# First FFN layer in plain fp32 on two row halves of the array, in place of two rounded parts

## What was changed

x is turned and copied once, as plain fp32, tile 0 on rows 0 to 63 and tile 1 on rows 64 to 127. Each hidden tile is one fp32 matmul of 64 rows, with the weights' copy on the same rows. The logits of two blocks come from one matmul whose weights hold the gate weights on both halves with zeros between. The splits of x on ScalarE and VectorE, the one-time splits of the weights, and the second addition for the logits go away; the gate weights come in two loads behind a memset.

```diff
-        gwr = sb("gwr", [P, 2 * NE], F32R)
+        gw2 = sb("gw2", [P, 2 * NE])
...
-        xs = [sb(f"xs{i}", [P, N], F32R) for i in range(2)]
+        xs = [sb(f"xs{i}", [P, W]) for i in range(2)]
...
-            def round_hi(k, par, half):
-
-                rows = slice(half * C, (half + 1) * C)
+            def copy_x(k, par):
+
                 act.wait_ge(x_turned, k + 1)
-                nc.scalar.activation(xs[par][rows, half * W:(half + 1) * W], pb[rows, :],
-                                     ACT.Copy).then_inc(hi_ready, 1)
+                wait(act, s_done, STEP * (k - 1))
+                nc.scalar.activation(xs[par][:, :], pb[:, :], ACT.Copy).then_inc(xs_ready, 1)
...
                     if q == 7 and has(s + 1):
-                        round_hi(s + 1, 1 - par, 0)
-                    if q == 10 and has(s + 1):
-                        round_hi(s + 1, 1 - par, 1)
+                        copy_x(s + 1, 1 - par)
...
-            def split_lo(k, par, half):
-                cols = slice(half * W, (half + 1) * W)
-                rows, others = slice(half * C, (half + 1) * C), slice((1 - half) * C, (2 - half) * C)
-                dve.wait_ge(hi_ready, 2 * k + half + 1)
-                nc.vector.tensor_tensor(xs[par][others, cols], pb[rows, :], xs[par][rows, cols].bitcast(F32),
-                                        ALU.subtract).then_inc(lo_ready, 1)
...
                 dve.wait_ge(logits_done, k + 1)
-                both = pb[:, 0:2 * T * NE].rearrange("p (t n e) -> p t n e", n=2, e=NE)
-                nc.vector.tensor_tensor(experts(part), both[:, :, 1, :], over_blocks(gbias, NE),
-                                        ALU.add).then_inc(part_ready, 1)
-
-            def add_hi_part(k):
-                dve.wait_ge(part_ready, k + 1)
-                both = pb[:, 0:2 * T * NE].rearrange("p (t n e) -> p t n e", n=2, e=NE)
-                nc.vector.tensor_tensor(experts(logit), both[:, :, 0, :], experts(part),
-                                        ALU.add).then_inc(logit_ready, 1)
+                nc.vector.tensor_tensor(experts(logit), pb[:, 0:T * NE].rearrange("p (t e) -> p t e", e=NE),
+                                        over_blocks(gbias, NE), ALU.add).then_inc(logit_ready, 1)
...
             def gate_logits(k, par):
-                pe.wait_ge(lo_ready, 2 * k + 2)
-                for b in range(T):
-                    last = nc.tensor.matmul(pb[:, 2 * b * NE:2 * (b + 1) * NE], xs[par][:, columns(b)],
-                                            gwr[:, :], start=True, stop=True)
+                pe.wait_ge(xs_ready, k + 1)
+                for j in range(TT):
+                    last = nc.tensor.matmul(pb[:, 2 * j * NE:2 * (j + 1) * NE], xs[par][:, j * P:(j + 1) * P],
+                                            gw2[:, :], start=True, stop=True)
                 last.then_inc(logits_done, 1)
...
-                if q < TILES:
-                    pe.wait_ge(lo_ready, 2 * s + q + 1)
-                nc.tensor.matmul(ps[g % SRING][:, :], w1h[:, c * P:(c + 1) * P], xs[par][:, tile_of(q)],
-                                 start=True, stop=False)
-                nc.tensor.matmul(ps[g % SRING][:, :], w1l[:, c * P:(c + 1) * P], xs[par][:, tile_of(q)],
-                                 start=False, stop=True).then_inc(s_done, 1)
+                if q == 0:
+                    pe.wait_ge(xs_ready, s + 1)
+                rows = slice(q % TILES * C, (q % TILES + 1) * C)
+                nc.tensor.matmul(ps[g % SRING][:, :], w1f[rows, c * P:(c + 1) * P], xs[par][rows, :],
+                                 start=True, stop=True).then_inc(s_done, 1)
```

More of the change, by code:

```diff
@@ L30 @@
 F32 = mybir.dt.float32
-F32R = mybir.dt.float32r
 U32 = mybir.dt.uint32
@@ L107, in tower @@
         kwv = sb("kwv", [C, 2])
-        per_row_sb = sb("per_row_sb", [P, NE + CHUNKS])
-        gw2 = per_row_sb[:, 0:NE]
-        b1s = per_row_sb[:, NE:NE + CHUNKS]
-        gwr = sb("gwr", [P, 2 * NE], F32R)
+        gw2 = sb("gw2", [P, 2 * NE])
+        b1s = sb("b1s", [P, CHUNKS])
         w1f = sb("w1f", [P, CHUNKS * P])
-        w1h = sb("w1h", [P, CHUNKS * P], F32R)
-        w1l = sb("w1l", [P, CHUNKS * P], F32R)
         w2f = sb("w2f", [P, CHUNKS * C])
@@ L163, in tower @@
         hb = [sb(f"hb{i}", [P, T * C]) for i in range(2)]
-        xs = [sb(f"xs{i}", [P, N], F32R) for i in range(2)]
-        part = sb("part", [P, T * NE])
+        xs = [sb(f"xs{i}", [P, W]) for i in range(2)]
         logit = sb("logit", [P, T * NE])
@@ L204, in tower @@
         sparse_in, b2_in = sem("sparse_in"), sem("b2_in")
-        hi_weights, ffn_weights, pos_ready, kv_weights, ones_ready, zero_ready = (
-            sem(x) for x in ("hi_weights", "ffn_weights", "pos_ready", "kv_weights", "ones_ready",
-                             "zero_ready"))
+        pos_ready, kv_weights, ones_ready, zero_ready = (
+            sem(x) for x in ("pos_ready", "kv_weights", "ones_ready", "zero_ready"))
         nb1_ready, b1d_ready, means_ready, centred, products_ready, bias_summed, out_weights = (
@@ L228, in tower @@
             sem(x) for x in ("std2_ready", "rstd2_ready", "xn_ready", "hb_ready"))
-        x_turned, hi_ready, lo_ready = sem("x_turned"), sem("hi_ready"), sem("lo_ready")
+        x_turned, xs_ready = sem("x_turned"), sem("xs_ready")
         logits_done, logit_ready, top_ready, topi_ready, topf_ready, gap_ready, egap_ready = (
@@ L235, in tower @@
                              "gates_ready"))
-        spread_ready, part_ready = sem("spread_ready"), sem("part_ready")
+        spread_ready = sem("spread_ready")
         g_turned, g_copied = sem("g_turned"), sem("g_copied")
@@ L252, in tile_of @@
             return slice(q % TILES * W, (q % TILES + 1) * W)
-        def columns(b):
-            return slice(b % 2 * W + b // 2 * P, b % 2 * W + (b // 2 + 1) * P)
         def blocks(buf):
@@ L287, in load_later_constants @@
                 sp.dma_start(kvaug[C:C + 1, :], kv_bias.unsqueeze(0)).then_inc(embed_in, 16)
-                for dst, src in ((per_row_sb, per_row), (w1f, w1), (w2f, w2)):
-                    sp.dma_start(dst[:, :], src[:, :]).then_inc(ffn_in, 16)
+                sp.wait_ge(zero_ready, 3)
+                for row in range(2):
+                    half = slice(row * C, (row + 1) * C)
+                    sp.dma_start(gw2[half, row * NE:(row + 1) * NE], per_row[half, 0:NE]).then_inc(ffn_in, 16)
+                for dst, src in ((b1s[:, :], per_row[:, NE:NE + CHUNKS]), (w1f[:, :], w1[:, :]),
+                                 (w2f[:, :], w2[:, :])):
+                    sp.dma_start(dst, src).then_inc(ffn_in, 16)
             def load(k, par):
@@ L315, in _ @@
             nc.gpsimd.memset(b2f[:, :], 0.0).then_inc(zero_ready, 1)
+            nc.gpsimd.memset(gw2[:, :], 0.0).then_inc(zero_ready, 1)
             nc.gpsimd.memset(naug[:, :, C:C + 1], 1.0).then_inc(ones_ready, 1)
             nc.gpsimd.memset(epsc[:, :], EPS).then_inc(ones_ready, 1)
-            pool.wait_ge(zero_ready, 2)
+            pool.wait_ge(zero_ready, 3)
             pool.dma_start(wt[0:C, 0:C], tok_w[:, :]).then_inc(sparse_in, 16)
@@ L321, in _ @@
             pool.dma_start(b2f[0:P:UN, :], b2[:, :]).then_inc(b2_in, 16)
[L323 to L328, removed]
             def center_tokens(k, par):
@@ L385, in step @@
             def step(s, par):
-                if s == -2:
-                    low_weights()
                 for q in range(STEP):
@@ L416, in _ @@
             nc.scalar.activation(warm[:, :], epsc[:, :], ACT.Sqrt)
[L418 to L421, removed]
             def square_heads(k):
@@ L501, in step @@
                         roots(s + 2)
-                    if q == 14 and s == -2:
-                        round_weights()
                     if q == GROUP - 1 and has(s - 1):
@@ L542, in kv_diagonals @@
                                         ALU.mult).then_inc(kv_weights, 1)
[L544 to L547, removed]
             def add_position(k, par):
@@ L766, in centre_out_weights @@
             def centre_out_weights():
-                dve.wait_ge(ffn_in, 3 * 16)
+                dve.wait_ge(ffn_in, 5 * 16)
                 dve.wait_ge(b2_in, 16)
@@ L823, in step @@
                         kv_diagonals()
-                    if q == 16 and s == -2:
-                        low_gate_weights()
                     if q == 1 and s == -1:
@@ L874, in step @@
                         scale_again(s + 1)
[L875 to L878, removed]
                     if q == 13 and has(s + 1):
@@ L881, in step @@
                     if q == 14 and has(s + 1):
-                        add_hi_part(s + 1)
                         top_values(s + 1)
@@ L1049, in step @@
                     if q == 9 and s == -1:
-                        pe.wait_ge(ffn_in, 3 * 16)
-                        pe.wait_ge(ffn_weights, 2)
+                        pe.wait_ge(ffn_in, 5 * 16)
                     if q == 14 and has(s + 1):
```

## What the kernel has to compute

```python
def _L0_ffn_ref(x, gate_w, gate_b, w1, b1, w2, b2, gamma, beta):
    B, S, H, F, E, K = (8, 1024, 64, 128, 16, 2)
    gate_logits = x @ gate_w + gate_b
    topk_vals, topk_idx = jax.lax.top_k(gate_logits, K)
    topk_w = jax.nn.softmax(topk_vals, axis=-1)
    h = jax.nn.relu(jnp.einsum('bsh,ehf->bsef', x, w1) + b1)
    expert_out = jnp.einsum('bsef,efh->bseh', h, w2) + b2
    sel = jnp.take_along_axis(expert_out, topk_idx[:, :, :, None], axis=2)
    moe = jnp.sum(topk_w[..., None] * sel, axis=2)
    y = x + moe
```

## Baseline

| | |
|---|---|
| time, median of 3 | 713.13 us |
| profiled execution, its time | 713.78 us |
| profiled execution, span | 711.9 us |
| TensorE matmul busy | 642.4 us, 90% |
| TensorE weight load busy | 352.4 us, 49% |
| VectorE busy | 577.2 us, 81% |
| ScalarE busy | 230.6 us, 32% |
| GpSimd busy | 419.4 us, 59% |
| mean granted TensorE clock | 0.974 |

### Its profile

One profiled execution on the slowest core, in us unless ns is written; L12 is line 12 of the kernel. 1 busy time (PEld: TensorE's weight loads), 2 busy tenths in 40 slices (PEclk: granted clock), 3 DMA queues, 4 the chain that ended last, 5 costly groups with the idle time before them and its releaser, 6 DMA issues. The chain is left out here.

```text
span 711.9 us, 10051 instructions
## 1 busy us (share of the span) xinstructions
PE 642.4 (90%) x3136; PEld 352.4 (49%) x3136; DVE 577.2 (81%) x1587; ACT 230.6 (32%) x420; POOL 419.4 (59%) x332
## 2 busy tenths in 40 slices
PE   2276999999999999999999999999999999999994
PEld 2263545455454545554555555545454554454451
DVE  4677888989798988979798898979889897949452
ACT  2022233333323333342324333332333333232331
POOL 2423566657566765756576565656666575657463
PEclk9858999999999999999999999999999999999998
DMA  4000000000010000100000000000000000000000
GB/s 164 15 16 0 1 1 6 26 1 29 1 31 0 31 1 0 30 1 30 1 31 0 1 31 1 29 1 30 1 13 19 0 16 1 15 1 16 1 16 15
DMA packets 5703, 11.17 MB, mean 16 GB/s; under 512 B 881, under 2 KB 1170, under 8 KB 5522
## 3 DMA queue, kind: packets, MB, share of 16 engines
q1 hardware_dynamic: 5266, 10.24, 4.4%
q10 hardware_dynamic: 288, 0.25, 0.1%
q0 software_dynamic: 96, 0.04, 0.0%
HBM read 6.33 MB, written 4.19 MB: 15 GB/s over the span
## 5 line engine op out<-in xcount | busy, mean ns | idle before, releaser
L382 POOL TENSOR_TENSOR hg<-rl,gt 128x512 f32<-128x512 f32 x192 | 248.8, 1318 | 174.2 <-ACT rl L491 174.2
L996 PE MATMUL ps<-xs,w1h 128*128 128x512 f32 x512 | 228.0, 445 | 29.1 <-DVE hg L759 27.2
L1011 PE MATMUL py<-hg,w2s 128*64 128x512 f32 x1024 | 251.8, 607 | 0.4 <-POOL hg L382 0.3
L759 DVE SCALAR_TENSOR_TENSOR hg<-ps,nb,gt 128x512 f32<-128x512 f32 x320 | 231.5, 735 | 19.2 <-PE ps L998 18.4
L998 PE MATMUL ps<-xs,w1l 128*128 128x512 f32 x512 | 203.6, 398 | 0.0
L491 ACT ACTIVATE rl<-ps,per_row_sb 128x512 f32<-128x512 f32 x192 | 124.1, 682 | 177.5 <-PE ps L998 176.2
L996 PEld LDWEIGHTS ps<-xs,w1h 128*128 128x128 f32 x512 | 96.8, 189 | 138.3 <-issue 63.3
L1011 PEld LDWEIGHTS py<-hg,w2s 128*64 128x64 f32 x1024 | 61.9, 136 | 121.8 <-issue 95.6
L998 PEld LDWEIGHTS ps<-xs,w1l 128*128 128x128 f32 x512 | 97.3, 190 | 11.8
L358 POOL TENSOR_TENSOR egap<-fixed_sb,gap 128x8 f32<-128x8 f32 x16 | 26.4, 1648 | 36.5 <-DVE gap L704 36.5
L677 DVE TENSOR_TENSOR xs<-pb,xs 64x512 fp32r<-64x512 f32 x32 | 22.0, 689 | 27.9 <-ACT xs L454 27.4
(11 more groups left out here) (103 smaller groups left out, 717.1 us busy)
## 6 DMA issues: line engine op xcount, KB each, us to landing
xin<-in_patches SPq DMA_DIRECT2D x16, 256.0 KB, 2.6
out<-res SPq DMA_DIRECT2D x16, 256.0 KB, 2.0
w1f<-in_w SPq DMA_DIRECT2D x1, 1024.0 KB, 6.8
w2f<-in_w SPq DMA_DIRECT2D x1, 512.0 KB, 7.6
posb<-in_pos SPq DMA_DIRECT2D x1, 256.0 KB, 4.4
fixed_sb<-in_fixed ACTq DMA_DIRECT2D x1, 140.0 KB
vectors_sb<-in_vectors ACTq DMA_DIRECT2D x1, 104.0 KB, 3.8
wt<-in_tok_w POOLq DMA_DIRECT2D x2, 16.0 KB, 4.6
```

The source lines that it names most:

```text
L382: nc.gpsimd.tensor_tensor(hg[g % GRING][:, :], rl[n % 2][:, :], gt[par][:, tile_of(q)], ALU.mult).then_inc(gated_pool, 1)
L759: nc.vector.scalar_tensor_tensor(hg[g % GRING][:, :], ps[g % SRING][:, :], nb1[:, c:c + 1], gt[par][:, tile_of(q)], ALU.max, ALU.mult).the ...
L996: nc.tensor.matmul(ps[g % SRING][:, :], w1h[:, c * P:(c + 1) * P], xs[par][:, tile_of(q)], start=True, stop=False)
L1011: last = nc.tensor.matmul(py[tile * C:(tile + 1) * C, :], w2s[:, c * C:(c + 1) * C], hg[(g + tile) % GRING][:, :], start=c == 0, stop=c == ...
```

## Measured

The kernel now needs 7.2% more time.

The changed kernel takes 764.94 us (median of 4) against 713.55 us (median of 4; three of these are the 713.13 us of the table before): the ratio is 1.0718, 95% interval 1.0697 to 1.0739, that is 51.4 us more. One of its four executions took 2354.68 us; the others lie between 764.43 and 765.17, and the ratio is built without it.

What follows compares the result with a forecast made beforehand. The prediction took TensorE to bound the kernel. Separated partners (3.6 us) and array shape changes (0.5 us), less 1.6 us of relief, gave +2.5 us a step, +40 us in 16 steps: 752 us, range 715 to 815 us.

Steps and rivals of the forecast that it cites:

- TensorE sets the time: Over a pipeline step of 44.5 us, TensorE is busy 42.86 us and VectorE 38.97 us, so TensorE bounds the kernel.
- Row halves overlap: In the first layer, matmuls on the two row halves run side by side, as column halves do in the second layer.
- a whole group of four costs what it did: Four first-layer tiles take about 1.87 us with the drain, against 1.86 us before: nothing won or lost on TensorE.
- 900 us or more without overlap: If row halves in the first layer did not overlap at all, 16 more turns a step: 900 us or more.
- Broken pairs: Calls between partner tiles give four of eight groups three turns instead of two: some 0.9 us each, 3.6 us a step.
- Changes of the array's shape: Switching TensorE's array shape around the calls between partner tiles costs an estimated 0.5 us a step.
- What comes off: VectorE's removed work and TensorE's waits on VectorE, partly absorbed by a slower TensorE, take 1.6 us off a step.
- The prediction's way to the other side: Separated partners fall wholly into TensorE's existing waits; lighter VectorE saves 0.8 us a step: 700 us; chance of faster 0.18.
- The step's length: One pipeline step of the kernel before was taken as 44.5 us, with 16 steps in all.

## Review

### Why the prediction was right

The kernel became 51.4 us slower, 713.55 to 764.94 us. Plain fp32 on two row halves keeps the pace of the rounded matmuls only while the halves run side by side, and this kernel's order keeps partners apart in four of the eight groups of a step: three of these groups take 35.8 us more than before, and all the work outside the first layer 21.1 us more, while the other groups take 6.4 us less: together, but for rounding, the 50.6 us by which the profiled span grew. The forecast was 752 us, between 715 and 815 (713 and 40 make 753).

- **TensorE sets the time: right.** With the gate work cut to 64 of 512 columns, so that buffers come free early, the kernel before takes 677.1 us and the changed one 737.6 us: 60.5 us more, and in neither does the first layer wait in the steady steps, so the loss is in TensorE's list of work itself. Sums over groups of tiles, here and below, are added up from the timelines, from start to start and over all steps.
- **Row halves overlap: right; that a whole group of four costs what it did: nearly.** Four tiles take 1.91 us on two row halves and 3.63 us on one and the same half. With all tiles on the same rows the kernel took 909.8 us; the prediction had 900 us or more without overlap. But it set 1.87 us with the drain against 1.86 us without the start and the end of a run. From start to start a whole group took 2.07 us before (405.14 to 407.21). In the two kernels with short gates the other four groups take 7.2 us less.
- **Broken pairs: the right cause, counted too often.** The prediction took 0.9 us in each of four groups, 57.6 us in 16 steps. In the two kernels with short gates the four groups differ by 46.4 us, 0.83 us in each of 56: the calls that break them come in 13 to 15 of the 16 steps. With short gates, moving these calls away from between partners won 39.6 us, 737.6 to 698.0, though one pair still fell apart since its second buffer came late. One pair more broken in each of 14 steps, at full width, cost 11.7 us.
- **Changes of the array's shape: too small.** 0.5 us a step, 8 us, was the estimate. The work outside the first layer takes 21.5 us more in the two kernels with short gates, 1.7 us of it in the changed logits; the patch embedding, unchanged, goes from 0.81 to 1.09 us between two runs of tiles. That the change of shape is what it pays for is likely, but was not tested alone. Together the terms were 65.6 us and measured 46.4 + 21.5 - 7.2, 60.7 us: that their errors mostly cancelled is luck.
- **What comes off: mis-sized, the term that made the forecast too low.** The prediction took off 1.6 us a step, 25.6 us, for VectorE's lighter load and for waits that a slower TensorE absorbs. Full-width gates cost the kernel before 36.5 us over the short ones and the changed kernel 27.4 us, so 9.1 us came off. What came off is one wait: at q = 24 to 26 three tiles took 2.45 us before and take 1.91 us now, so that this broken pair costs nothing at full width. The prediction's way to the other side, broken pairs that fall into waits, thus holds for one group of the four. The wait at a step's start stayed: the groups of the first four tiles take 59.5 us in all in either kernel. VectorE's load has little part: the kernel before with the split's work left out, 30.1 of the 79.1 us of busy time that VectorE lost, takes 712.8 us, 0.14% less than with it (0.04% to 0.24%, about 1 us). So 60.5 less 9.1 us make the 51.4 us.
- **The step's length** was taken as the span over 16, 44.5 us. The traces have 40.9 us from one bias matmul of the second layer to the next step's, in the steady part, and 44.8 us in the changed kernel. The terms used not this length but the 16 steps, which were too many for the broken pairs.

Keeping partners next to each other in TensorE's order is not enough. With the calls moved for that alone, the changed kernel took 774.9 us, and the kernel before, which has no partners, took 760.5 us with the same moves: a sum on GpSimd came late, then VectorE's statistics, then the gate products behind them. With attention moved two places later it took 760.1 us, and only with the two gate products of a pair next to each other in VectorE's order 716.8 us, 43.3 us less. A pair needs both of its PSUM buffers free at once. Two gate products next to each other were not tried in the kernel before, so it stays open what that alone would win there. Three calls more behind whole groups, and two of GpSimd's operations later, gave 709.8 us, ratio 0.9939 (0.9922 to 0.9956) to the kernel before. Which of the six first moves cost the kernel before how much of its 47 us was not taken apart.

### What to carry to other kernels

Tiles on row halves win their time only as pairs: read TensorE's program order for anything of another shape between partners, and the order of the engines that free their buffers for work between the two releases. A pair that falls apart shows as busy time and not as idle time, so compare the start-to-start time of a run of one, two and four tiles, with the start and the end of the run on both sides of a comparison. Count the steps in which a call is really made. Before counting on the relief of an engine that is 81% busy, take that work out alone: here 30 us of it were worth 1 us.

### What the runs showed of the hardware

A lone fp32 tile of 64 rows and 512 columns takes 1.05 us and two side by side take 1.06 us, four in a run 1.91 us; the second tile of a pair is free. The Trainium skill (TensorE: Matmul & The Clock Gate, The mechanism) says that matmuls themselves keep program order, and only weight loads are pulled ahead; the trace agrees: the partner was not taken past the work between at 431.94 us, where a tile alone came after 1.99 us of logits and Gram matrix.

The granted clock can fall after a short stop: in the kernel before with its calls moved, TensorE stood idle for 2.08 us before 410.48 us, and the clock was 0.68 and then 0.50, that is 1.2 GHz, up to 414 us, before it was full again. The length of the stop does not tell: the changed kernel with the same moves stands idle for some 1.74 us at this place in 14 steps; after the stop that ended at 418.65 us the clock stayed at 1.00, after the one that ended at 372.02 us it was 0.50 from 374 to 376 us. Eight instructions of the second layer took 3.24 us in the first of these stretches against 1.94 us at full clock, so that stop cost more than its own length.
